# The constant rows of two routed experts, made from a split bias in three fp32r products per block instead of two fp32 ones

**Profiler page.** The page is one execution under the profiler, slowest core; times in us unless marked ns, Lnnn a source line. Parts: engine busy times, 40 slices in busy tenths (PEclk is TensorE's granted clock), DMA queues, the critical chain, the costliest instruction groups (busy, mean ns, idle before and its releaser), DMA issues. The chain is left out here.

```text
span 1381.6 us, 21045 instructions
## 1 busy us (share of the span) xinstructions
PE 1197.1 (87%) x7224; PEld 1057.1 (77%) x7224; DVE 828.1 (60%) x1718; ACT 550.6 (40%) x1011; POOL 541.4 (39%) x396
## 2 busy tenths in 40 slices
PE   4889999999999999982777888755999799999995
PEld 3668888888888888871666776644887699999994
DVE  1455776655445555545677888865555566666662
ACT  3335566544221111212253434423443355555552
POOL 2222334222200000006664224220567378888886
PEclk9869999999999999995888899966999899999998
DMA  7001110101109971113111000005444667767662
GB/s 260 31 19 40 35 46 17 46 16 28 35 20 136 166 121 39 40 28 132 32 31 47 16 15 15 31 16 169 157 165 155 169 149 161 162 163 169 148 122 39
DMA packets 107260, 116.99 MB, mean 85 GB/s; under 512 B 12574, under 2 KB 98046, under 8 KB 107058
## 3 DMA queue, kind: packets, MB, share of 16 engines
q1 hardware_dynamic: 63954, 70.94, 17.0%
q0 software_dynamic: 21552, 33.91, 11.2%
q10 hardware_dynamic: 21680, 11.16, 6.2%
HBM read 69.29 MB, written 46.55 MB: 84 GB/s over the span
## 5 line engine op out<-in xcount | busy, mean ns | idle before, releaser
L2274 POOL DMA_INDIRECT out<-expert_out,ew_idx x80 | 139.7, 1746 | 34.4 <-issue 20.4
L1315 POOL DMA_INDIRECT gathered<-ffn_out,slots x32 | 35.9, 1122 | 237.7 <-POOLq L251 226.3
L243 PE MATMUL X<-expert_hin,ew_h 128*128 128x320 f32 (+1 forms) x384 | 120.7, 314 | 2.4 <-DVE expert_hin L1877 1.7
L244 PE MATMUL X<-expert_hin,ew_h 128*128 128x320 f32 (+1 forms) x384 | 119.8, 312 | 0.0
L245 PE MATMUL X<-expert_hin,ew_l 128*128 128x320 f32 (+1 forms) x384 | 119.7, 312 | 0.0
L2283 POOL DMA_INDIRECT ew_gains<-batch_gates,ew_batch x80 | 90.4, 1131 | 43.9 <-issue 22.9
L650 ACT ACTIVATE f_parts<-X 128x512 fp32r<-128x512 f32 x66 | 35.8, 595 | 179.3 <-PE X L1153 179.3
L799 DVE TENSOR_TENSOR f_parts<-f_hid,f_parts 128x512 fp32r<-128x512 f32 x64 | 58.0, 907 | 81.6 <-ACT f_parts L571 81.5
L1145 PE MATMUL Y<-rw,f_hS 128*128 (+1 forms) x396 | 100.5, 402 | 0.0
L1163 PE MATMUL X<-rw,f_parts 128*128 (+1 forms) x264 | 93.9, 394 | 1.5 <-DVE f_parts L908 1.5
L2025 POOL DMA_INDIRECT expert_rows<-x,slot x64 | 66.5, 1038 | 58.2 <-DVE x L2135 38.5
(11 more groups left out here) (394 smaller groups left out, 3527.5 us busy)
## 6 DMA issues: line engine op xcount, KB each, us to landing
expert_rows<-a_mem ACTq DMA_DIRECT2D x1, 10320.0 KB, 91.1
ew_rows<-expert_rows SPq DMA_DIRECT2D x16, 645.0 KB, 4.5
ew_raw<-in_L_ffn_w_gate SPq DMA_DIRECT2D x16, 352.0 KB
ew_raw<-in_L_ffn_w_up SPq DMA_DIRECT2D x16, 352.0 KB
a_xn<-ffn_rows SPq DMA_DIRECT2D x33, 128.0 KB, 2.2
ffn_out<-f_hid SPq DMA_DIRECT2D x33, 128.0 KB, 1.7
staging<-in_L_ffn_w SPq DMA_DIRECT2D x8, 512.0 KB, 3.6
x_residual<-c_x SPq DMA_DIRECT2D x8, 512.0 KB, 2.9
```

Source lines behind the costliest of these rows:

```text
L243: pe.matmul(out, wh, xh, start=start, stop=False)
L244: pe.matmul(out, wh, xl, start=False, stop=False)
L2274: pool.indirect_dma_start(dram["out"], bass.IndirectOffsetOnAxis(idx[:, un.q, j:j + 1], 0), sw.out[:, un.q, j, :], None, compute_op=ALU.ad ...
```

**Old kernel.**

| what | value |
|---|---|
| runs | 1385.43, 1385.71, 1389.81 us |
| median | 1385.71 us |
| span of the profiled execution | 1381.6 us |
| mean granted TensorE clock | 0.916 of full speed |
| TensorE (PE) busy | 1197.1 us, 87% |
| weight load (PEld) busy | 1057.1 us, 77% |
| VectorE (DVE) busy | 828.1 us, 60% |
| ScalarE (ACT) busy | 550.6 us, 40% |
| GpSimd (POOL) busy | 541.4 us, 39% |

**Task.**

```python
top1 = jnp.argmax(gate_probs, axis=-1)
one_hot = jax.nn.one_hot(top1, N_ROUTING, dtype=xf.dtype)
masked = xf[None, :, :] * one_hot.T[:, :, None]
h = jax.nn.relu(jnp.einsum('end,edh->enh', masked, w1) + b1[:, None, :])
expert_out = jnp.einsum('enh,ehd->end', h, w2) + b2[:, None, :]
routing_output = expert_out.sum(axis=0)
shared = jax.nn.relu(xf @ sw1 + sb1) @ sw2 + sb2
return (routing_output + shared).reshape(B, S, D)
```

**Patch.** A second tile holds relu(b1) rounded to fp32r (`rbh`, one more ScalarE instruction in the setup), a third the rest (`rbl`, one more VectorE instruction in the setup). Each block's two fp32 matmuls give way to `product3` of the split column with the split block of w2. The first matmuls of the setup now wait for `rbh`, one instruction later than for `rb1`, and the constant rows wait for `rbl`.

```diff
+        rbh, rbl = t("rb1h", [P, 2, HT0], F32R), t("rb1l", [P, 2, HT0], F32R)
...
-        SV = Steps("state vones keep4 cum0 gwd nsum flag den g gflag omg coef gahalf gaabs ga wog downp gbhalf gbabs gb")
-        SA = Steps("silu b1 rb1 qkT vT woT eg sa ca cb sb gb sa1 ca1")
+        SV = Steps("state vones keep4 cum0 gwd nsum flag den g gflag omg coef gahalf gaabs ga wog downp rbl gbhalf gbabs gb")
+        SA = Steps("silu b1 rb1 rbh qkT vT woT eg sa ca cb sb gb sa1 ca1")
...
             act.activation(rb1[:], X[:, 3, 8:24].rearrange("p (e h) -> p e h", e=2), ACT.Relu).then_inc(sa, 1)
+            act.activation(rbh[:], X[:, 3, 8:24].rearrange("p (e h) -> p e h", e=2), ACT.Relu).then_inc(sa, 1)
...
             v.tensor_scalar(down_place[:], place[:], -1.0, float(S0 - 1), ALU.mult, ALU.add).then_inc(sv, 1)
+            v.tensor_tensor(rbl[:], rb1[:], rbh[:].bitcast(F32), ALU.subtract).then_inc(sv, 1)
...
-            pe.wait_ge(sa, SA(0, "rb1"))
+            pe.wait_ge(sa, SA(0, "rbh"))
...
                     if c == NC - 2 and i == 5:
                         pe.wait_ge(low_w, NW)
                         pe.wait_ge(ba, BA(NC - 1, "combT"))
+                        pe.wait_ge(sv, SV(0, "rbl"))
                         for o in range(2):
                             for h in range(HT0):
-                                for j in range(2):
-                                    ins = pe.matmul(X[:, 2, o * D:(o + 1) * D], rb1[:, o, h:h + 1].to_broadcast([P, P]), rw2[:, o, h, j].bitcast(F32),
-                                                    start=h == 0 and j == 0, stop=h == HT0 - 1 and j == 1)
+                                ins = product3(pe, X[:, 2, o * D:(o + 1) * D], rbh[:, o, h:h + 1].to_broadcast([P, P]), rbl[:, o, h:h + 1].to_broadcast([P, P]),
+                                               rw2[:, o, h, 0], rw2[:, o, h, 1], h == 0, h == HT0 - 1)
                         ins.then_inc(krow_pe, 1)
```

**Predicted.** TensorE was taken to bound the kernel at the constant rows: 13.8 - 5.7 = 8.1 us removed, 0.1 to 0.4 us of setup added, net 7.9 us, 1385.7 - 7.9 = 1377.8 us; predicted 1378.0 us, range 1374.0 to 1383.0 us.

**After the run.** New time over old: 0.9945, so faster.

| what | before | after |
|---|---|---|
| median | 1385.71 us | 1377.70 us |
| lowest and highest of 7 runs each | 1382.68 to 1390.07 us | 1374.92 to 1379.38 us |
| span of the profiled execution | 1381.6 us | 1376.3 us |
| mean granted TensorE clock | 0.916 | 0.914 |
| TensorE busy | 1197.1 us | 1190.9 us |

The ratio after to before is 0.9945, with a 95% interval of 0.9927 to 0.9963: 0.55% faster, or 7.6 us of 1385.7 (5.1 to 10.1 us). The medians differ by 8.0 us.

The account below looks back on a forecast made before the run.

Parts of the forecast that it names:

- What bounds the place: Constant rows: TensorE bounds the kernel, waiting only a few microseconds until 620 us, for VectorE results following its own products.
- The size: Constant rows' stretch: 13.8 us of fp32 matmuls become 48 x 0.118 = 5.7 us of fp32r, removing 8.1 us.
- The term for the new products: Constant rows: 48 fp32r matmuls of 256 columns at 0.118 us each, 5.7 us in all.
- No new wait: In the stretch, VectorE's and ScalarE's other work finishes within first few microseconds; no new wait above some tenths expected.
- The added setup: Setup: one ScalarE Relu ahead of TensorE's first products and one largely hidden VectorE subtraction, together adding 0.1 to 0.4 us.
- The way to the other side: Second part or second layer: transfers or a falling clock give back 6 to 8 us, leaving 1385 us; within-0.3% chance 0.12.

**Why the prediction was right.**

The prediction was 1378.0 us, and 1377.7 us was measured; the mechanism held, and that the two agree to 0.3 us is luck in part, as the measured gain is known only to 2.5 us either way. The main cause of the gain is that 32 plain fp32 matmuls of 256 columns held TensorE's fixed order for 13.81 us, 0.432 us each, while the 48 fp32r matmuls that make the same rows (but for low times low, which is left out) hold it for 5.49 us, 0.114 us each. The granted clock was 1.00 in both stretches. With the fp32 products put back and all else of the change kept, the kernel took 1387.2 us, 1.0008 [0.9994, 1.0022] of the time before; with 32 fp32r matmuls instead of 48, the stretch fell to 3.65 us. Kind, not count, sets the price.

Point by point:

- *What bounds the place.* The prediction said that TensorE bounds the kernel there, with few waits behind until 620 us, all for results that follow from its own work. Confirmed: TensorE's two longest waits from 320 to 620 us, 2.1 and 1.5 us, both for VectorE, are the same in both traces (the kernel before also waited 0.4 us for transfers). ScalarE's longest wait for TensorE in the stretch shrank from 15.5 to 7.8 us, and VectorE's for ScalarE from 13.7 to 6.3 us. The other engines waited for TensorE, not the other way. With the fp32r products made twice the stretch was 5.5 us longer than in the changed kernel and the median, 1382.9 us, 5.2 us higher.
- *The size.* The old stretch less the new was put at 8.1 us, with a pace of 0.118 us taken from the shared expert's matmuls of the same width. Measured 13.81 - 5.49 = 8.32 us. The term for the new products was 0.2 us too large, as they ran at 0.114 us.
- *No new wait.* None came with the change itself. The margin is finite: with only 2 matmuls left in the stretch, TensorE waited 0.48 us for VectorE.
- *The added setup.* Put at 0.1 to 0.4 us; this term was too large. ScalarE's instructions overlap, so TensorE's first products behind them moved from 19.30 to 19.38 us, 0.08 us. VectorE's subtraction took 0.16 us and nobody waited for it.
- *The way to the other side.* It was said that the parts behind or the clock could give the gain back and leave 1385 us. The times did not bear it out: full pass-on of 8.2 us lies within the measured 5.1 to 10.1 us. Nor did the traces: from the first transpose behind the stretch to the end it took 1023.1 us before and 1023.8 us after, and 1022.5 to 1025.0 us with other counts and kinds of matmul in the stretch, in no order of its length. But the single profiled pair does look like that story, with spans of 1381.6 and 1376.3 us, only 5.3 us apart, and here the clock has to be read.

The windows of the kernel before (start and end in us, length; busy time of each engine with its instructions; PEclk; DMA share, GB/s), and then of the changed one:

```profile
240.00:250.00 10.00, 10.00 (x74) 8.92 (x73) 5.89 (x16) 2.95 (x6) 1.07 (x1) 1.00 0.31 107
250.00:260.00 10.00, 9.90 (x54) 7.87 (x54) 6.25 (x14) 6.51 (x14) 6.89 (x6) 1.00 0.15 52
280.00:290.00 10.00, 10.00 (x53) 8.99 (x52) 3.07 (x13) 0.89 (x4) 1.54 (x2) 0.66 0.03 9
320.00:330.00 10.00, 10.00 (x62) 9.06 (x62) 3.48 (x14) 1.35 (x3) 2.02 (x3) 0.83 0.21 52
```

```profile
240.00:250.00 10.00, 10.00 (x60) 8.90 (x59) 5.26 (x13) 2.28 (x4) 0.82 (x1) 0.73 0.29 105
250.00:260.00 10.00, 9.89 (x53) 8.29 (x53) 4.12 (x9) 5.87 (x13) 5.85 (x5) 0.93 0.15 54
280.00:290.00 10.00, 10.00 (x68) 9.09 (x67) 4.37 (x15) 2.28 (x4) 0.00 (x0) 0.83 0.00 0
320.00:330.00 10.00, 10.00 (x51) 8.78 (x52) 3.60 (x14) 0.90 (x2) 1.01 (x1) 0.66 0.19 39
```

All of this lies ahead of the changed products; from 0 to 240 us the granted clocks of the two profiles agree within 0.01 in every 10 us. TensorE is busy for all but about a tenth of a microsecond in each of these windows, yet the granted clock drops below 1.00 in some, part of the window at 1.2 GHz instead of 2.4. In the four windows the clock missing is 0.34 + 0.17 = 0.51 of a window before (5.1 us of full clock) and 0.27 + 0.07 + 0.17 + 0.34 = 0.85 after (8.5 us). That is 3.4 us more, against the 2.3 us by which the changed kernel came late to the stretch. The clock is thus large enough to explain the late start, but the link is not one for one: the profile with the fp32 products put back lacked 3.5 us of clock more than the kernel before, up to 350 us, and came only 0.9 us later. The anchors read: 2.3 us later into the stretch, 8.3 us less in it, hence 6.0 us earlier at the last transposes of the normed rows (353.3 against 359.3 us), 4.9 us earlier at the last transposes of the second part (607.5 against 612.4 us), and 5.3 us at the end. The late start isn't the edit's doing as far as the traces tell: six profiled kernels, five of which have the same code ahead of the products, reached them at 344.7 (the kernel before) and at 345.6, 346.0, 346.6, 347.0 and 348.8 us. That the kernel before came first of the six may be chance: its setup differs, but that setup alone left the repeated times where they were. One profiled pair scatters by more than a quarter of this gain; the repeated runs give the size and the trace gives the place.

The pace has a likely reason, which is argued and not shown. The Trainium skill, FP8 and Floating Point Precision, section TensorE Precision Notes, says that true fp32 takes four passes through the array, and that reduced-precision fp32 reads the 4-byte number and cuts it short. The runs agree in size: 0.432 / 0.114 = 3.8. The Trainium skill, TensorE: Matmul & The Clock Gate, section Back-to-back issue gap, gives columns / 2.4 + 2.5 ns at full clock for the gap of a matmul by itself; by that rule, an estimate, 256 columns take 109 ns, and 0.114 us was measured in a stream with a weight load for each. If a reduced product is one pass, a split into three of them costs three passes where two fp32 products cost eight. What was measured is the pace; the passes themselves no row shows.

What stays open: with 32 fp32r matmuls the mean time was 8.6 us under before, and with 2 of them 10.6 us, where their stretches are 10.2 and 12.9 us shorter. The first lies within its interval (4.0 to 10.5 us). The second does not (6.1 to 11.9 us), so scatter alone is a weak account of it. In the one profile of each, the time behind the stretch was 1025.0 and 1023.9 us against 1023.1 us before, and the stretch began 4.1 and 1.9 us later than before: more of the shortfall lies ahead of the edit than behind it. Whether that holds for the runs that were not profiled is open.

**What to carry to other kernels.**

Where TensorE's order is fixed and the engines around it wait for it, look for plain fp32 matmuls whose operands already exist in split form: three fp32r products of the parts were 2.5 times shorter than two fp32 products of one unsplit and one split operand (5.49 against 13.81 us), for one small cast, 0.08 us ahead of TensorE's first products, and one small subtraction that nobody waited for. Take the pace of the new matmuls from a neighbour of the same width and the same habit of changing weights; it was right to 4%. Look also at how long the others still wait there: after the change VectorE's longest wait was 6.3 us, but with the stretch cut to 0.9 us TensorE waited 0.48 us for VectorE. Before a profiled pair is read as "part of the gain was lost", compare where both executions stood when they reached the edit.

**What was not expected of the hardware.**

The granted clock fell to 0.66 in a 10 us window in which TensorE was busy throughout, and the window with the 0.66 moved from one profile to the next (280 to 290 us before, 320 to 330 us after; each had 0.83 in the other's window). Busy is not the same as at full clock. Both times the fall came within the attention's matmuls of only 65 columns. In the kernel before, their pairs went from 0.44 to 0.69 us at 282.3 us, and the shared expert's 256-column matmuls behind them ran 0.21 us apart instead of 0.12:

```profile
281.89 0.44 PE L987 MATMUL X<-a_state,a_sigma 64*128 64x65 f32 x2
282.26 0.69 PE L986 MATMUL X<-a_v,a_scores 128*128 128x65 f32 x2
...
285.41 0.41 PE L1052 MATMUL Y<-sw,f_parts 128*128 128x256 f32 x1
285.62 0.41 PE L1053 MATMUL Y<-sw,f_parts 128*128 128x256 f32 x1
```

How long the clock then stays low differed between profiles, and why is not shown. Over six profiles of nearly the same code the arrival at an edit near 345 us moved by up to 4.1 us; that the clock alone moved it is likely and not shown.

A weight load whose 128 columns are one repeated column cost neither more nor less than one of a full block: the loads took 188 ns in the median, as the shared expert's did, and the matmuls followed at 0.114 us, a little under the 0.118 us of the shared expert's.
